# A four-stage graph network on one core: the eight-head attention passes without the list of chunk pairs

**Trace summary.** How to read it: one execution, slowest core, us unless ns; L and a number is a source line. 1 busy time by engine, 2 the same in 40 slices (tenths; PEclk the granted TensorE clock), 3 DMA queues, 4 the chain that set the end, 5 groups by cost and what they waited for, 6 DMA issues and landing times. The chain is left out here.

```text
span 6944.1 us, 89379 instructions
## 1 busy us (share of the span) xinstructions
PE 4528.4 (65%) x25295; PEld 3328.9 (48%) x25295; DVE 3961.1 (57%) x9708; ACT 3543.0 (51%) x9146; POOL 3615.6 (52%) x3889
## 2 busy tenths in 40 slices
PE   6776444436667367665777895767895777794443
PEld 4554333323444244443555794545794555682332
DVE  5322223335667366676888656878655888682233
ACT  5333222334544345455666575656574666564554
POOL 3655566656662666505666215666215666216664
PEclk8555666666677666677888897888897888996676
DMA  2211233334442444346677336767336766333332
GB/s 87 57 50 53 76 92 94 91 100 109 112 113 59 116 111 112 90 154 197 196 198 197 105 99 198 199 197 197 105 97 195 197 198 195 120 110 112 92 91 87
DMA packets 411181, 878.56 MB, mean 127 GB/s; under 512 B 98215, under 2 KB 218825, under 8 KB 407249
## 3 DMA queue, kind: packets, MB, share of 16 engines
q0 software_dynamic: 209680, 608.73, 31.5%
q1 hardware_dynamic: 201025, 264.11, 12.1%
HBM read 755.91 MB, written 117.69 MB: 126 GB/s over the span
## 5 line engine op out<-in xcount | busy, mean ns | idle before, releaser
L939 POOL DMA_INDIRECT ring<-tab_kv,idx_i x1044 | 989.6, 948 | 704.0 <-issue 289.5
L939 POOL DMA_INDIRECT ring<-tab_z,src_i x880 | 839.3, 954 | 484.6 <-issue 246.4
L1015 PE MATMUL pp<-ring,scratch 128*128 128x264 f32 x1760 | 779.4, 576 | 416.9 <-DVE acc L1213 223.4
L1388 PE MATMUL pp<-ring,oh 128*128 128x256 f32 x1760 | 589.0, 492 | 649.0 <-DVE acc L1522 209.9
L958 PE MATMUL pq<-Qs,oht 128*128 x4176 | 676.1, 309 | 422.2 <-DVE X L1125 205.9
L1213 DVE TENSOR_TENSOR acc<-acc,pp 128x264 f32 x1576 | 668.9, 424 | 400.5 <-PE pp L1015 112.4
L1522 DVE TENSOR_TENSOR acc<-acc,pp 128x256 f32 x880 | 370.5, 421 | 881.0 <-DMA rows_i<-in_dst 236.6
L1388 PEld LDWEIGHTS pp<-ring,oh 128*128 128x128 f32 x1760 | 412.8, 247 | 825.3 <-issue 512.5
L1045 ACT ACTIVATE oht<-oht,part_c 128x1024 bf16<-128x1024 bf16 x284 | 325.2, 1145 | 943.2 <-DMA oht<-lo_row_p 494.3
L1015 PE MATMUL pp<-ring,X 128*128 128x264 f32 x2088 | 647.4, 440 | 173.8 <-DVE acc L1213 71.4
L958 PEld LDWEIGHTS pq<-Qs,oht 128*128 128x128 bf16 x4176 | 435.5, 109 | 639.6 <-issue 512.1
(11 more groups left out here) (382 smaller groups left out, 9175.2 us busy)
## 6 DMA issues: line engine op xcount, KB each, us to landing
oht<-lo_row_p SPq DMA_DIRECT2D x174, 256.0 KB
oht<-lo_row_s SPq DMA_DIRECT2D x110, 256.0 KB
drow<-in_dst SPq DMA_DIRECT2D x25, 1024.0 KB
tab_h<-hs SPq DMA_DIRECT2D x25, 1024.0 KB, 4.4
tab_kv<-X SPq DMA_DIRECT2D x50, 396.0 KB
tab_kv<-X SPq DMA_DIRECT2D x50, 384.0 KB
ring<-tab_kv,idx_i POOLq DMA_INDIRECT x1044
ring<-tab_z,src_i POOLq DMA_INDIRECT x880
```

Of the source, the lines that this page charges most:

```text
L939: nc.gpsimd.indirect_dma_start(out=one(w, c, 0, row), out_offset=None, in_=table, in_offset=bass.IndirectOffsetOnAxis(ap=idx[:, w * WC + c ...
L1015: last = nc.tensor.matmul(pp[(w * NU + n) % NB][:, 0:W8], oh[:, w % 2, UC * n + c, :], one(w, UC * n + c, 0, W8), start=(c == 0), stop=(c ...
L1388: last = nc.tensor.matmul(bank[:, c * D:(c + 1) * D], oh[:, b, 2 * k + c, :], ring[:, b, k, c, :], start=True, stop=True)
```

**Timings so far.**

| | before |
|---|---|
| median of 3 runs | 6955.69 us (6938.75 to 6960.71) |
| profiled execution, its own time | 6945.84 us |
| profiled execution, span of the trace | 6944.1 us |
| TensorE busy | 4528.4 us (65%) |
| VectorE (DVE) busy | 3961.1 us (57%) |
| ScalarE (ACT) busy | 3543.0 us (51%) |
| GpSimd (POOL) busy | 3615.6 us (52%) |
| gathers of the three eight-head passes (`tab_kv`) | 1044 into `ring` + 348 into `H` |

**Task.**

```python
x = ln(x + relu(x @ W + segment_sum((x @ M)[src], dst)))           # layer 0
x = ln(x + gat(gat(x)))                                            # layer 1, 4 heads, twice
for l in range(3):                                                 # layer 2, 8 heads, D = 256
    Q, K, V = typed(x, W_Q[l]), typed(x, W_K[l]), typed(x, W_V[l])
    kt = typed(K[src], W_E[l], edge_type)
    scores = sum(Q[dst] * kt, -1) / scale * mu[l].T[edge_type]
    e = exp(scores - segment_max(scores, dst)[dst])
    w = e / (segment_sum(e, dst)[dst] + 1e-10)
    x = norm_and_ffn(x, segment_sum(V[src] * w, dst))
x = ln(x + block_matmul(segment_sum(x[src] * norm, type8 * N + dst)))   # layer 3
```

**Change tried.** The list of pairs, its tables and their copies in DRAM are left out. The eight-head passes use the list of 440 chunks and its tables, as the four-head passes do: one matrix product and one addition a chunk, 16 a window where there were 8. The order on VectorE is laid out anew for them.

```diff
-PAIRS = (E + 255 * T) // 256
-PAIRS += -PAIRS % 8
-CH = 2 * PAIRS
...
-    ORDER_V_DOTS = order("s0 W0 P6 s1 R0 W1 P7 s2 t D1 s3 A0 R1 W2 D2 s4 A1 W3 D3 A2 s5 R2 A3 s6 A4 s7 R3 A5")
+    ORDER_V_DOTS = order("s0 W0 P12 s1 P13 R0 P14 W1 P15 s2 t D1 s3 A0 R1 A1 W2 A2 D2 A3 s4 A4 W3 A5 D3 A6 s5 A7 R2 A8 "
+                         "s6 A9 s7 A10 R3 A11")
...
-        NQ, UC = WC // 4, 2 if lay.pair else 1
-        NU, NB = WC // UC, 3 if dots else 5
+        NQ, NU, NB = WC // 4, WC, 3 if dots else 5
...
-                                                        Qs[:, bass.ds(tl[p], 1), r, :].rearrange("p a d -> p (a d)"),
+                                                        Qs[:, bass.ds(tl[c], 1), r, :].rearrange("p a d -> p (a d)"),
...
-                        for c in range(UC):
-                            last = nc.tensor.matmul(pp[(w * NU + n) % NB][:, 0:W8], oh[:, w % 2, UC * n + c, :], one(w, UC * n + c, 0, W8),
-                                                    start=(c == 0), stop=(c == UC - 1))
+                        last = nc.tensor.matmul(pp[(w * NU + n) % NB][:, 0:W8], oh[:, w % 2, n, :], one(w, n, 0, W8),
+                                                start=True, stop=True)
...
-                        for g, n in enumerate(LN):
-                            nc.gpsimd.indirect_dma_start(
-                                out=rtp[0:n, g, :], out_offset=None, in_=rec.rearrange("(c e) f -> c (e f)", e=P),
-                                in_offset=bass.IndirectOffsetOnAxis(ap=map_i[0:n, g:g + 1], axis=0)).then_inc(s_ip, 16)
...
-                        e.wait_ge(s_yp, 1)
-                        e.wait_ge(s_gr, bank_s)
-                        nc.scalar.copy(dsth, bc(dstp[:, :].rearrange("p (w c) -> p w c", c=WC), 2, HD)).then_inc(s_xp, 1)
...
-                        ties(lastp, dstp, CH)
-                        for k in range(bank_p):
-                            breaks(pen_p, NW, k, bank_s).then_inc(s_pv, 1)
-                        spread(link, NWS, part_s, 0)
-                        rows(NW)
-                        spread(link_p, NW, part_p, part_s)
```

More of the change, by code:

```diff
@@ L46 @@
 LG = 4
-LN = [min(P, CH - g * P) for g in range(LG)]
 LNS = [min(P, CHS - g * P) for g in range(LG)]
@@ L53 @@
 NHALF = WC // 2 * P
-assert CH % WC == 0 and 0 < LN[-1] and 0 < LNS[-1] and 0 < EXTRA < EP and NSORT % 2 == 0 and CH <= 512
+assert 0 < LNS[-1] and 0 < EXTRA < EP and NSORT % 2 == 0 and CHS <= 512
 assert NWS * WC - CHS == WC // 2 and NWS >= T
-Lay = namedtuple("Lay", "nw pair tile lo lo_row pen link")
+Lay = namedtuple("Lay", "nw tile lo lo_row pen link")
 assert EJ == RG * RP and EJ % SORT_J == 0
@@ L131, in build @@
     X = keep("X", [P, T + 1, D])
-    idx3_i = keep("idx3_i", [P, CH], I32)
-    map_i = keep("map_i", [P, LG], I32)
+    idx3_i = keep("idx3_i", [P, CHS], I32)
     H = keep("H", [P, T, D])
@@ L365, in build @@
             send = s.sb("send", [P, T + 1])
[L366 to L372, removed]
             upper = s.sb("upper", [P, P])
@@ L387, in build @@
             q_f = s.sb("q_f", [T, CHS])
-            qp_f = s.sb("qp_f", [T, PAIRS])
-            own = s.sb("own", [T, 2, T])
-            ends = s.sb("ends", [T, 2])
+            own = s.sb("own", [T, T])
+            ends = s.sb("ends", [T, 1])
             tiles_s = s.sb("tiles_s", [1, CHS], I32)
-            tiles_p = s.sb("tiles_p", [1, PAIRS], I32)
             s_vp, s_up, s_mp, s_qt, s_qm = (s.sem(n) for n in ("vp", "up", "mp", "qt", "qm"))
-            s_qp, s_qn, s_ts, s_kt = (s.sem(n) for n in ("qp", "qn", "ts", "kt"))
+            s_ts, s_kt = (s.sem(n) for n in ("ts", "kt"))
             drow = s.sb("drow", [EP, 2, SORT_J, EP], I32)
@@ L504, in _ @@
                             relation_copy(u - 18)
-                    e.wait_ge(s_ts, 2)
+                    e.wait_ge(s_ts, 1)
                     e.dma_start(keep_ts, tiles_s[:, :]).then_inc(s_kt, 16)
-                    e.dma_start(keep_tp, tiles_p[:, :]).then_inc(s_kt, 16)
                     for t in range(NSORT - 3, NSORT):
                         y_out(t)
-                    e.wait_ge(s_kt, 32)
+                    e.wait_ge(s_kt, 16)
                     e.wait_ge(s_ho, 16 * LAYERS * NT * HALVES)
@@ L713, in _ @@
                             nc.vector.tensor_scalar(tiles_s[:, :], pty[0:1, 0:CHS], float(T - 1), None, ALU.min).then_inc(s_ts, 1)
[L714 to L740, removed]
@@ L828, in build, with tables @@
     neg_i = keep("neg_i", [P, P])
-    def tables(es, pair):
-        nw, n, steps_ = (NW, CH, PAIRS) if pair else (NWS, CHS, CHS)
+    def tables(es):
         own = lambda name, shape, dt=F32: es.enter_context(nc.sbuf_tensor(nc.make_name(name, True), shape, dt))
-        return Lay(nw, pair, own("tile_", [1, steps_], I32), own("lo_", [P, n]), lo_row_p if pair else lo_row_s,
-                   own("pen", [P, nw, P + 1], BF16), own("link", [P, nw, 2 * LH], BF16))
+        return Lay(NWS, own("tile_", [1, CHS], I32), own("lo_", [P, CHS]), lo_row_s,
+                   own("pen", [P, NWS, P + 1], BF16), own("link", [P, NWS, 2 * LH], BF16))
     def tiles_at(engine, table, i, n):
@@ L862, in attend @@
         US = NU // NS
-        quads = lambda w: NQ if lay.pair or w < nw - 1 else NQ // 2
+        quads = lambda w: NQ if w < nw - 1 else NQ // 2
         count = lambda w: QU * quads(w)
@@ L1008, in agg @@
                             e.wait_ge(s_ex, w + 1)
-                        if dots and n == NU - 1:
+                        if dots and n == NU - 2:
                             e.wait_ge(s_mp, w + 1)
@@ L1028, in _ @@
                                 qrows(r, tl, p)
-                            elif kind == "h" and 0 < r < nw:
+                            elif kind == "h" and 0 < r < nw and p < 2 * quads(r):
                                 qhalf(r, tl, p)
-                            elif kind == "n" and r + 1 < nw:
+                            elif kind == "n" and r + 1 < nw and p < 2 * quads(r + 1):
                                 qhalf(r + 1, tn, p)
@@ L1096, in _ @@
                             columns(2 * r + 2)
-                        if dots and r >= 2:
+                        if dots and r >= 2 and quads(r - 2) == NQ:
                             own_share(r - 2)
@@ L1220, in _ @@
                         for kind, p in order_v:
-                            if kind == "s" and r < nw:
+                            if kind == "s" and r < nw and p < 2 * quads(r):
                                 dot(r, p)
-                            elif kind == "R" and r < nw:
+                            elif kind == "R" and r < nw and p < quads(r):
                                 red(r, p)
@@ L1262, in sum_edges @@
                 w_c = s.sb("w_c", [P, CHS])
-                dstp = s.sb("dstp", [P, CH])
-                lop = s.sb("lop", [P, CH])
-                pen_p = s.sb("pen_p", [P, NW, P + 1], BF16)
-                link_p = s.sb("link_p", [P, NW, 2 * LH], BF16)
                 change = s.sb("change", [P, P])
                 lastd = s.sb("lastd", [1, NWS * WC])
-                lastp = s.sb("lastp", [1, CH])
-                conn = s.sb("conn", [1, CH])
-                single = s.sb("single", [1, CH])
-                row_l = s.sb("row_l", [1, NW, 2, LH], BF16)
+                conn = s.sb("conn", [1, NWS * WC])
+                single = s.sb("single", [1, NWS * WC])
+                row_l = s.sb("row_l", [1, NWS, 2, LH], BF16)
                 ones_r = s.sb("ones_r", [1, P], BF16)
                 lo_b = s.sb("lo_b", [P, LG, P], BF16)
-                lo_bp = s.sb("lo_bp", [P, LG, P], BF16)
-                (s_in, s_ip, s_t, s_tp, s_w, s_gr, s_pv, s_y, s_yp, s_r, s_l, s_b, s_lo, s_lop, s_src, s_los, s_h, s_ld, s_lp, s_kt,
-                 s_pn, s_x, s_xp) = (s.sem(n) for n in (
-                     "in", "ip", "t", "tp", "w", "gr", "pv", "y", "yp", "r", "l", "b", "lo", "lop", "src", "los", "h", "ld", "lp", "kt",
-                     "pn", "x", "xp"))
-                bank_s, bank_p = -(-NWS // 4), -(-NW // 4)
+                (s_in, s_t, s_w, s_gr, s_pv, s_y, s_r, s_l, s_b, s_lo, s_src, s_los, s_h, s_ld, s_kt, s_x) = (s.sem(n) for n in (
+                     "in", "t", "w", "gr", "pv", "y", "r", "l", "b", "lo", "src", "los", "h", "ld", "kt", "x"))
+                bank_s = -(-NWS // 4)
                 LW = 7
-                part_s, part_p = -(-NWS // LW), -(-NW // LW)
+                part_s = -(-NWS // LW)
                 cut = (LG - 1) * P
                 field = lambda r_, g, n, f: r_[0:n, g, :].rearrange("p (e f) -> p f e", f=REC)[:, f, :]
-                assert bank_s < len(pp) and bank_p <= len(pp)
+                assert bank_s < len(pp)
             s_g = [[s.sem(f"g{b}{k}") for k in range(BP)] for b in range(RB)]
@@ L1347, in _ @@
                         e.wait_ge(s_in, 32)
-                        for k, f in enumerate((F_SRC, F_LO, F_DST, F_I8, F_W)):
+                        for k, f in enumerate((F_SRC, F_LO, F_DST, F_I8, F_W, F_I3)):
```

(121 more changed lines are left out.)

38 lines of the change are left out of this document (5 added, 33 removed).

**Forecast.** It took VectorE, the fullest engine, to bound the eight-head passes: 6956 us plus 111 for three passes minus 30 for the set-up gave 7037, rounded to 7040 us, range 6910 to 7190 us.

**Effect.** New time over old: 1.0099, so slower.

| | before | after |
|---|---|---|
| median of 10 runs | 6939.24 us (6928.23 to 6960.71) | 7011.74 us (6992.0 to 7022.17) |
| profiled execution, span | 6944.1 us | 7015.2 us |
| TensorE busy | 4528.4 us | 4631.7 us |
| VectorE busy | 3961.1 us | 4078.1 us |
| GpSimd busy | 3615.6 us | 3554.2 us |

The ratio after to before is 1.0099, with a 95% interval of 1.0085 to 1.0113: the kernel is slower by 1%.

A forecast was written before the change was run, and what follows sets the result against it.

The forecast's parts named there:

- VectorE's work for a window grows by 8 x 422 ns = 3.4 us, from 19.8 to 23.2 us: Eight-head passes: 8 more additions at 422 ns raise VectorE's work a window by 3.4 us, to 23.2 us.
- that the window grows only as VectorE, the fullest engine, has more to do: Eight-head passes: VectorE at 80% would give 28.8 us a window; additions filling its waits make it 27.3, from 24.6.
- keeps the gaps from vanishing: Eight-head passes: TensorE's lead of three chunks, not three pairs, and 16 tile numbers read keep gaps; no separate size.
- Fewer windows, 27.5 in place of 29: Eight-head passes: 440 gathers for 464 cut windows; a pass goes from 714 to 751 us, three cost 111 us more.
- Set-up, 30 us off the path: Set-up before the first edge products: dropping the tables of pairs saves 30 us, about GpSimd's 29.36 us ring stall.
- The other side: Additions fall wholly into VectorE's idle 4.8 us a window: passes save 111 us, set-up 30, about 6815 us; faster: chance 0.20.

**Why the prediction was right in its direction and close in size, and where it was not.**

The measured outcome is 7011.74 us where 6939.24 us were taken before, ratio 1.0099 (1.0085 to 1.0113).

**The main cause.** Eight more additions a window, each of which both takes VectorE's time and holds one of three PSUM banks that now carries one chunk and not two. So there are 16 turns of a bank (TensorE fills it, VectorE empties it) a window in place of 8, and TensorE may be three chunks ahead in place of six; it works in a fixed order, so what stands behind a waiting product waits too.

On the same single list, as ratios to the kernel before: two chunks to a bank and one addition for both 0.9837; two chunks to a bank and two full additions, so VectorE's work without the turns, 0.9924; one chunk to a bank, with 8 tile numbers read (the numbers that say to which 128 nodes a chunk's sums go), 1.0091; the changed kernel, with 16 numbers read, 1.0099. The first three leave out that two neighbouring chunks may belong to different tiles. Counted in this order the 182 us that single chunks cost are 60 us for VectorE's work with the order in which it stands, 116 us for the turns with the shorter lead, and 6 us, inside the intervals, for the numbers. The two are not independent: with the 16 turns kept and the additions cut to 16 of 264 columns the kernel took 6910.46 us (0.9944), so turns with short additions cost 74 us, and their length then 108 us. So the turns are worth 74 to 116 us and VectorE's time for the additions 60 to 108 us, by which is counted first. The single list itself wins 113 us against the kernel before (0.9837), by its windows and the lighter set-up.

In VectorE's time between 3300 and 3800 us it reads so (busy time and reductions of each trace; a window has four reductions):

| kernel | windows in 500 us | us a window | VectorE busy | VectorE idle |
|---|---|---|---|---|
| before | 20.5 | 24.4 | 19.6 | 4.8 |
| single list, one addition for two chunks | 20.75 | 24.1 | 19.5 | 4.6 |
| single list, two additions from a shared bank | 20.25 | 24.7 | 22.1 | 2.6 |
| 16 turns, short additions | 20.0 | 25.0 | 18.2 | 6.8 |
| changed kernel | 18.75 | 26.7 | 22.3 | 4.4 |

The extra work goes into VectorE's idle time for the most part where the banks are shared, and does not where each chunk takes a turn. The three passes together, from the reductions' first and last starts (81.75 windows), say the same: 24.5 us a window with one addition for two chunks, 24.9 us with two additions from a shared bank, 26.4 us with one chunk to a bank and 8 tile numbers read, 26.5 us in the changed kernel. Counted in this order, 1.5 of the 2.0 us by which a window grew are the turns.

**VectorE's work for a window grows by 8 x 422 ns = 3.4 us, from 19.8 to 23.2 us: too much.** The additions do take 422 ns, but VectorE's busy time grew to 333.76 us in 400 us in which 15 windows ended, 22.3 us a window, so by 2.5 us. An addition overlaps the instruction behind it, which starts 0.33 us after it, so its row's duration overstates what it adds.

**The step that failed: that the window grows only as VectorE, the fullest engine, has more to do.** The prediction took 27.3 us a window from VectorE's work at 85% fullness; the traces show 26.7 us between 3400 and 3800 us, and 26.5 us over the first pass. The size is near. But the same work with two chunks to a bank left VectorE busy for 89% of the time and a window at 24.7 us in the same stretch, so the fullness was not a property of VectorE. The prediction named the three banks, but only as what "keeps the gaps from vanishing", and gave them no term; with the additions from shared banks taken first, the turns cost 116 us and VectorE's work 60 us.

The Trainium skill, "PSUM — Partial Sum Buffer", section Terms, says that a write of TensorE and a read of VectorE on the same bank and quadrant (32 consecutive partitions) at once are an error. In this kernel a product waits until the addition that reads its bank has ended, which it must in any case, as it overwrites what the addition reads. No run here let the two meet; what the trace shows is the price of the order, 117 waits and 77.8 us in 500 us, where pairs had 11 waits and 19.0 us.

**Fewer windows, 27.5 in place of 29: right, but a term was missing beside it.** With one addition for two chunks a window took 24.5 us, as before, and the third pass was 35 us shorter from the first reduction to the last product, where 1.5 windows are 37 us. After the change, though, the tail of a pass grew too: from 21.3, 20.6 and 20.3 us in the three passes to 37.0, 35.2 and 37.0 us between the last reduction and the last product on the ring, 47 us in all. The prediction left this out. It is mostly the time of the additions and not the turns that lengthens a tail: in the third pass it took 25.3 us with one addition for two chunks, 34.8 us with two full additions from a shared bank, and 29.6 us with 16 turns and short additions.

**Set-up, 30 us off the path: the term was mis-sized by the stage in front.** The first edge sum with its set-up came out 25.2 us shorter, near the 30. But the sorting stage before it, where the change only takes work away (calculations of VectorE above all), ended 11.8 us later (776.3 in place of 764.5 us), and in the six other kernels without the pair list it ended between 775.6 and 782.6 us. So 13.4 us were left of it. Why the sorting takes longer stays open: GpSimd's scatters there wait 155.5 us for VectorE's indices where they waited 145.5 us, but no run tried what in the order of the work causes that.

**How the sum came out near.** A pass before was put at 29 windows of 24.6 us, 714 us. With windows of 26.5 us the prediction's sum gives 3 x (27.5 x 26.5 - 714) = 44 us, and with 30 us off for the set-up +14 us. The 47 us of the three tails and the 17 us that the set-up fell short bring it to about +78 us, where the runs show +72.5 us. The prediction had +81 us. So a window that was put 0.8 us too high, 66 us in all, stood in for the missing tails and the set-up that was put too high: that the sum came out within 10 us was luck.

**The other side** (additions wholly in VectorE's idle time, 6815 us) did not come. It was right about how much work that idle time can take where the banks are shared: with two chunks to a bank, going from 8 to 16 full additions lengthened a window by only 0.4 us, and that kernel took 6889.39 us, where 8 additions took 6834.02 us.

**What to carry to other kernels.**

When two engines hand work over through a few PSUM banks, count the turns and the lead (banks times work per bank) beside the busy times: halving what a bank holds halves the lead, and idle time of the emptying engine that looks free for more work is then kept open by the turns. Read it from the waits: many waits of TensorE for the same emptying instruction, while the emptying engine does long instructions between. To price an instruction apart from its turn, double it on the same bank, and shorten it with the turns kept; and take its cost from start to start, not from its duration.

**What the runs showed of the hardware.**

An addition of 264 columns took 422 ns and one of 16 columns 164 ns on 128 partitions, so more than a third of the long one does not go with the columns. From start to start the long one took 0.33 to 0.34 us.

A gather that GpSimd issues beside a long copy of VectorE takes longer. In the set-up after the change (start, duration):

```profile
792.50 2.28 DVE L1360 COPY rt<-dstc 128x3584 f32<-128x3584 f32 x1 [0.25 <-issue]
...
793.23 2.37 POOL L1260 DMA_INDIRECT ring<-tab_y,src_i  x1 [0.30 <-issue]
```

The gathers around it take 0.95 us. In the kernel before, the copy of the same pair took 2.03 us and the gather 2.25 us. The Trainium skill, "SBUF — State Buffer", section "SBUF: two separate sides", calls this the "DVE blocks DMA" trap: GpSimd cannot write the descriptors of its DMA while an fp32 copy within SBUF holds the port pair that it shares with VectorE. The trace agrees, as far as one gather before and one after can show it; whether the copy is held up too, no row here shows.
